# A two-layer decoder on one core: each attention head's keys and queries laid into their own 32 partitions

## The diff under test

Within a group of four heads, head g's three parts of 8 columns now lie in rows 32g to 32g+23. The select matmuls write 128 rows in that layout. The keys are copied once for a group, with no mask, and the causal layer's masking by VectorE is gone. Score and maximum matmuls read 24 to 27 rows of one quadrant. The two rows that carry a head's negated maximum lie in its quadrant: four 128x128 transposes bring them, zeros elsewhere, and VectorE adds the turned bank to the queries. Constant rows come from a bias of the copies instead of DMA. In the cross attentions a maximum step takes one head and two tiles of queries in place of two heads and one tile, and the last 32 keys of the four heads are spread by GpSimd into a masked block of 128 columns, so that one matmul serves them all. The mask of the layer 0 cross attention comes into the keys by one matmul of one row instead of a DMA. The plan's lengths are shortened to match.

```diff
 SK = 154
 SKP = P + 32
-ST = 3 * GH * DH
-MR = ST + 2 * GH
-MK = MR + 1
+HR = 32
+ST = 3 * DH
+MR = ST + 1
+MK = MR + 2
 LSCALE = 1024.0
 MSCALE = 256.0
...
         plan.append((f"{name} tail", 5))
 
-    attention("lin", 9, 1, 16)
+    attention("lin", 7, 1, 16)
     plan.append(("norm 1", 6.2))
-    attention("cross 0", 6, 12, 12)
+    attention("cross 0", 5, 10, 10)
     plan.extend([("norm 2", 6.2), ("unit norm", 4.25), ("logits", 16.1), ("weights", 14), ("slots", 6),
...
@@ -228,7 +224,8 @@
         self.hid = sb(name("hid"), [P, NT, S])
         self.neg_max = sb(name("neg_max"), [P, NG, NT, GH])
         self.m_full = sb(name("m_full"), [P, NT, GH])
-        self.m_parts = sb(name("m_parts"), [P, NT, 2, GH], F16)
+        self.m_parts = sb(name("m_parts"), [P, NT, P], F16)
+        self.m_part = self.m_parts[:, :, :].rearrange("p t (g r) -> p t g r", g=GH)
         self.rden = sb(name("rden"), [P, 2, NT, GH])
         self.heads_1 = sb(name("heads"), [P, NT, D + 1])
         self.heads = self.heads_1[:, :, 0:D]
...
@@ -262,8 +259,6 @@
         self.kp = self.hid
 
 
-        self.k_dense = self.pt[:, 1, 0:2, :].rearrange("p a b -> p (a b)").bitcast(F16)\
-            .rearrange("p (g k) -> p g k", g=NG)
         self.disp, self.comb = self.pt[:, 0, :, :], self.pt[:, 1, :, :]
         self.qp, self.qn = self.disp, self.comb
         self.kpre = self.o_sb
...
@@ -599,6 +594,15 @@
                                 .then_inc(w.rstd_ready, 1)
                             npow[0] += 1
 
+                        def spread_rest(a):
+
+                            pool.wait_ge(w.stacked, a.past("stacked") + 2 * NG)
+                            nc.gpsimd.tensor_tensor(w.k_rest[:, :, :, :],
+                                                    w.k_st[:, :, P:SKP].unsqueeze(2).to_broadcast([P, NG, GH, HR]),
+                                                    quadmask[:, :].unsqueeze(1).unsqueeze(3).to_broadcast([P, NG, GH, HR]),
+                                                    ALU.mult).then_inc(w.k_spread, 1)
+
+                        _, cross0, cross1, *_ = attentions(w)
                         x = w.x[:, :, 0:D]
                         yield at("lin select")
...
@@ -677,9 +685,12 @@
                             if i < 2:
                                 pe.wait_ge(w.split, a.past("split") + i + 1)
                             n, hi, lo, sel = (a.nk, w.k_hi, w.k_lo, select) if keys else (S, w.q_hi, w.q_lo, select_q)
-                            out = bank[take_bank("select", i)][0:ST, 0:n]
+                            out, masked = bank[take_bank("select", i)][:, 0:n], keys and a.kind == "cross_key"
                             mm(out, sel[:, 0, G, :], hi[:, 0:n], start=True, stop=False)
-                            mm(out, sel[:, 1, G, :], lo[:, 0:n], start=False, stop=True).then_inc(w.selected, 1)
+                            last = mm(out, sel[:, 1, G, :], lo[:, 0:n], start=False, stop=not masked)
+                            if masked:
+                                last = mm(out, mask_row[:, :], w.bias_k[:, :], start=False, stop=True)
+                            last.then_inc(w.selected, 1)
 
                         def max_step(n):
 
@@ -689,24 +700,27 @@
                             out = bank[take_bank("max", n)]
                             if a.self_keys:
                                 qt, g = i // GH, i % GH
-                                mm(out[:, 0:a.nk], w.q_st[0:ST, G, qt * P:(qt + 1) * P], w.k_st[0:ST, G, g, 0:a.nk],
+                                r = slice(HR * g, HR * g + MR)
+                                mm(out[:, 0:a.nk], w.q_st[r, G, qt * P:(qt + 1) * P], w.k_st[r, G, 0:a.nk],
                                    start=True, stop=True).then_inc(w.max_scored, 1)
                                 return
 
-                            qt, g = i // 2, 2 * (i % 2)
-                            out, K = out[:, 0:2 * SKP].rearrange("p (j k) -> p j k", j=2), a.rows(False)
-                            last = mm(out, w.q_st[0:K, G, qt * P:(qt + 1) * P], w.k_st[0:K, G, g:g + 2, 0:SKP],
-                                      start=True, stop=a.kind == "cross_key")
+                            q2, g = i // GH, i % GH
+                            r = slice(HR * g, HR * g + MR)
+                            for j in range(2):
+                                qt = 2 * q2 + j
+                                last = mm(out[:, j * SKP:(j + 1) * SKP], w.q_st[r, G, qt * P:(qt + 1) * P], w.k_st[r, G, 0:SKP],
+                                          start=j == 0, stop=True, skip_group_check=True)
                             if a.kind == "cross_full":
-                                last = mm(out, bigeye[:, :], bias_q[:, qt, :].unsqueeze(1).to_broadcast([P, 2, SKP]),
-                                          start=False, stop=True)
+                                last = mm(out[:, 0:2 * SKP].rearrange("p (j k) -> p j k", j=2), bigeye[:, :],
+                                          bias_q[:, 2 * q2:2 * q2 + 2, :], start=False, stop=True, skip_group_check=True)
                             last.then_inc(w.max_scored, 1)
 
                         def turn_max(G):
                             k = take_bank("turn", G)
                             pe.wait_ge(w.m_parts_ready, a.past("m_parts") + G + 1)
                             for qt in range(NT):
-                                last = tr(w.bank16[k][ST:MR, qt * P:(qt + 1) * P], w.m_parts[:, qt, :, :], eye16[:, :])
+                                last = tr(w.bank16[k][:, qt * P:(qt + 1) * P], w.m_parts[:, qt, :], eye16[:, :])
                             last.then_inc(w.m_turned, 1)
 
                         def score(G, tile):
@@ -717,25 +731,21 @@
                                     pe.wait_ge(w.m_rows, a.past("m_rows") + G + 1)
                                 else:
                                     pe.wait_ge(w.stacked, 2 * G + 2)
-                                    pe.wait_ge(w.k_masked, G + 1)
-                            K = a.rows(True)
                             if a.self_keys or tile < GH:
                                 kt, g = divmod(tile, GH)
                                 lo = kt * P if a.kind == "causal" else 0
-                                out = bank[k]
-                                last = mm(out[:, lo:S], w.k_st[0:K, G, g, kt * P:(kt + 1) * P], w.q_st[0:K, G, lo:S],
+                                out, r = bank[k], slice(HR * g, HR * g + (MK if a.has_max else ST))
+                                last = mm(out[:, lo:S], w.k_st[r, G, kt * P:(kt + 1) * P], w.q_st[r, G, lo:S],
                                           start=True, stop=a.kind != "cross_full")
                                 if a.kind == "cross_full":
                                     last = mm(out, bigeye[:, :], bias_kq[:, 0, :], start=False, stop=True)
                             else:
 
-                                for g in range(GH):
-                                    out = w.p[32 * g:32 * g + 32, k, :]
-                                    last = mm(out, w.k_st[0:K, G, g, P:SKP], w.q_st[0:K, G, :], start=True,
-                                              stop=a.kind != "cross_full")
-                                    if a.kind == "cross_full":
-                                        last = mm(out, bigeye[0:32, 0:32], bias_kq[0:32, 1, :], start=False, stop=True,
-                                                  tile_position=(0, 32 * g))
+                                if G == 0:
+                                    pe.wait_ge(w.k_spread, 1 if a.kind == "cross_key" else 2)
+                                last = mm(bank[k], w.k_rest[:, G, :, :], w.q_st[:, G, :], start=True, stop=a.kind != "cross_full")
+                                if a.kind == "cross_full":
+                                    last = mm(bank[k], bigrep[:, :], bias_kq[0:HR, 1, :], start=False, stop=True)
                             last.then_inc(w.scored, 1)
 
                         def weigh(u):
...
@@ -1032,24 +1042,17 @@
                         def stack_rows(i):
                             G, keys = i // 2, i % 2 == 0
                             act.wait_ge(w.selected, a.past("selected") + i + 1)
-                            if keys and a.kind == "causal":
-
-                                copy(w.k_dense[0:ST, G, :], w.bank[a.bank_of("select", i)][0:ST, :]).then_inc(w.stacked, 1)
-                                return
-                            if not keys:
-                                copy(w.q_st[0:ST, G, :], w.bank[a.bank_of("select", i)][0:ST, :]).then_inc(w.stacked, 1)
-                                return
-                            for g in range(GH):
-
-                                last = actv(w.k_st[0:ST, G, g, 0:a.nk], w.bank[a.bank_of("select", i)][0:ST, 0:a.nk], ACT.Identity,
-                                            scale=colmask[0:ST, g:g + 1])
-                            last.then_inc(w.stacked, 1)
```

(61 more changed lines are left out.)

56 lines of the change are left out of this document (29 added, 27 removed).

## What the kernel has to compute

```python
# causal linear attention of layer 0
q = relu(q) + 1e-6; k = relu(k) + 1e-6
kv = cumsum(einsum('bhld,bhle->bhlde', k, v), axis=2)
out = einsum('bhld,bhlde->bhle', q, kv) / maximum(einsum('bhld,bhld->bhl', q, cumsum(k, axis=2)), 1e-6)
# cross attention on 154 context rows: one mask over keys (layer 0), one over queries and keys (layer 1)
scores = einsum('bhqd,bhkd->bhqk', q * 8 ** -0.5, k)
attn = softmax(where(mask == 0, -inf, scores)); out = einsum('bhqk,bhkd->bhqd', attn, v)
# last sublayer: encoder layers with unmasked self attention over 512 keys, top 2 of 4 by a gate, per batch
top = top_k(mean(x) @ gate_w.T + gate_b, 2)
out = sum(gate[e] * encoder_layer(x, weights[e]) for e in top)
```

## Where the time went without the edit

| quantity | value |
|---|---|
| time, median of 3 | 1650.08 us |
| span of the profiled execution | 1640.2 us |
| PE (TensorE matmul) busy | 1349.0 us, 82% |
| DVE (VectorE) busy | 953.0 us, 58% |
| ACT (ScalarE) busy | 800.4 us, 49% |
| POOL (GpSimd) busy | 85.7 us, 5% |

### One profiled run, no edit

The page is one execution under the profiler, slowest core; times in us unless marked ns, Lnnn a source line. Parts: engine busy times, 40 slices in busy tenths (PEclk is TensorE's granted clock), DMA queues, the critical chain, the costliest instruction groups (busy, mean ns, idle before and its releaser), DMA issues. The chain is left out here.

```text
span 1640.2 us, 19847 instructions
## 1 busy us (share of the span) xinstructions
PE 1349.0 (82%) x7204; PEld 590.3 (36%) x7204; DVE 953.0 (58%) x2544; ACT 800.4 (49%) x1598; POOL 85.7 (5%) x81
## 2 busy tenths in 40 slices
PE   5687778988986899789948877798798789977995
PEld 4433323645323223422333332364542322242223
DVE  2376833246516883788458674514562588469846
ACT  0185532323333676458617654133243358745872
POOL 0001000001000000100010000000100100020002
PEclk9999998998997899989978989799899789988998
DMA  6100000000002000100010000000000200010000
GB/s 143 32 1 1 1 1 0 1 1 0 1 0 71 0 1 1 52 0 1 1 43 5 1 1 1 0 1 1 1 1 1 71 0 1 1 52 0 1 1 13
DMA packets 14224, 20.83 MB, mean 13 GB/s; under 512 B 3817, under 2 KB 10477, under 8 KB 13849
## 3 DMA queue, kind: packets, MB, share of 16 engines
q1 hardware_dynamic: 14121, 19.49, 4.4%
HBM read 18.41 MB, written 1.05 MB: 12 GB/s over the span
## 5 line engine op out<-in xcount | busy, mean ns | idle before, releaser
L1060 ACT ACTIVATE pt<-psum 128x512 f32<-128x512 f32 x672 | 365.3, 606 | 252.1 <-PE psum L726 153.1
L1213 DVE TENSOR_REDUCE neg_max<-psum 128x1 f32<-128x512 f32 x512 | 324.7, 686 | 60.6 <-PE psum L692 57.9
L726 PE MATMUL psum<-q_st,k_st 104*128 104x512 f16 (+4 forms) x896 | 289.9, 369 | 13.8 <-ACT pt L1058 4.3
L760 PE MATMUL psum<-pt,v 128*32 128x512 f32 (+3 forms) x2048 | 252.1, 566 | 6.7 <-DVE pt L1241 5.7
L692 PE MATMUL psum<-k_st,q_st 96*128 96x512 f16 x512 | 200.6, 419 | 25.3 <-ACT q_st L1040 14.4
L726 PEld LDWEIGHTS psum<-q_st,k_st 104*128 104x128 f16 (+2 forms) x896 | 81.7, 98 | 183.6 <-DVE neg_max L1213 62.3
L1217 DVE TENSOR_REDUCE neg_max<-psum 128x2 f32<-128x320 f32 x256 | 113.2, 487 | 46.4 <-PE psum L701 34.2
L1044 ACT ACTIVATE k_st<-psum,colmask 96x160 f16<-96x160 f32 (+1 forms) x256 | 116.2, 535 | 43.3 <-PE psum L682 42.8
L598 POOL TENSOR_TENSOR rstd<-var,half 128x4 f32<-128x4 f32 x44 | 45.5, 1034 | 1383.6 <-DVE var L1290 1383.6
L692 PEld LDWEIGHTS psum<-k_st,q_st 96*128 96x128 f16 x512 | 51.2, 102 | 136.6 <-ACT pt L1060 34.1
L1058 ACT COPY pt<-psum 128x512 f32<-128x512 f32 (+3 forms) x256 | 91.5, 504 | 12.5 <-PE psum L726 12.5
(11 more groups left out here) (216 smaller groups left out, 1801.1 us busy)
## 6 DMA issues: line engine op xcount, KB each, us to landing
ew<-in_ew SPq DMA_DIRECT2D x8, 578.0 KB, 3.7
er<-in_er SPq DMA_DIRECT2D x8, 448.0 KB, 4.5
ew<-in_ew SPq DMA_DIRECT2D x8, 193.0 KB, 2.5
x_T<-in_x_T SPq DMA_DIRECT2D x4, 256.0 KB, 3.1
x<-in_x SPq DMA_DIRECT2D x4, 256.0 KB, 3.7
out<-x SPq DMA_DIRECT2D x4, 256.0 KB, 2.3
w_a<-in_w_a SPq DMA_DIRECT2D x1, 768.0 KB
rows<-in_rows SPq DMA_DIRECT2D x1, 576.0 KB
```

The costliest lines, as they stand in the source:

```text
L726: last = mm(out[:, lo:S], w.k_st[0:K, G, g, kt * P:(kt + 1) * P], w.q_st[0:K, G, lo:S], start=True, stop=a.kind != "cross_full")
L760: last = mm(w.p[32 * g:32 * g + 32, 3, lo:S], w.v[k0:k1, kt, c:c + 32], w.pt[k0:k1, u % 2, 0 if rest else g, lo:S], start=kt == 0, stop=kt ...
L1060: actv(w.pt[:, u % 2, g, :], bank, ACT.Exp).then_inc(w.weighted, 1)
L1213: V.tensor_reduce(w.neg_max[:, G, qt, g:g + 1], w.bank[a.bank_of("max", n)][:, 0:a.nk], AX.X, ALU.max, negate=True).then_inc(w.reduced, 1)
```

## Forecast, written ahead of the run

No engine was taken to bound the whole span; TensorE bound the expert groups and VectorE the expert maxima. Terms 26 + 5 + 15 - 8 - 3 = 35 us took 1650 to 1615 us, range 1575 to 1648.

## Timing with the edit

The kernel now needs 10.5% more time.

The changed kernel takes 1817.2 us, median of 4 (1814.59 to 1839.31), against 1650.39 us: a ratio of 1.1045, 95% interval 1.098 to 1.1109. It is 10% slower, 167 us, where 35 us less was forecast.

What follows compares the result with a forecast made beforehand.

Steps and rivals of the forecast that it cites:

- the strongest way to slower: Expert groups: narrow matmuls or a less busy TensorE pull the clock to half speed, about 1670 us; chance of slower 0.11.
- the four stretches of expert groups: Two experts in each of two rounds, 164 us in all, which would grow by a third at half clock.
- the overlap: Expert groups: neighbouring matmuls in different quadrants overlap, so VectorE's 33 of 41 us binds; up to 28 us, counted as 15.
- the maxima are bound by VectorE: Expert maxima before the groups: VectorE busy 35.85 of 41 us, with reductions of 686 ns that stay.
- Copies of keys: After selects, three of four ScalarE key copies go, 26 us; in the causal layer 64 VectorE copies go, 5 us.
- 26 + 5 - 8 - 3 = 20: Gains from key copies, less 8 us for adding maxima back and 3 us for two short cross maxima matmuls replacing one.
- The addition of the maxima: Negated maxima return by 128x512 additions from PSUM instead of 8x512 copies: 64 cost 16 us more, half on the path, 8 us.

## Afterwards

### Why the prediction was wrong

The main cause: the score and maximum matmuls now work on 24 to 27 of the array's 128 rows, and TensorE's clock is granted at half speed for long stretches, even where TensorE is busy throughout. With those matmuls put back on all 128 rows, and nothing else changed (so that heads were summed instead of kept apart), the kernel took 1566.7 us instead of 1817.2, and its mean granted clock was 0.94 instead of 0.75. The narrow rows therefore cost 250 us, whatever their overlap gave back included. A version that also keeps the heads apart, with masked copies written by VectorE, took 1610.7 us at a clock of 0.93, so the summing of heads is not what brought the time back.

- The step that failed first is the clock. The forecast's sum took it as it was, 1.00 in the expert groups, and kept its fall as the strongest way to slower, within a chance of 0.11 and with a time of 1670 us. It fell to 0.65 in the expert groups and 0.50 in the expert maxima (0.85 before).
- The price of that way was also too small. It counted the four stretches of expert groups at 41 us each, 164 us, and a third of them. The groups are longer than the one window that was read (in the second round of the kernel before, 1.00 from 1341 to 1423 us), at half clock a unit of them (four scores, the four maxima beside them, and the matmuls with the values) grew from 3.09 to 4.39 us, which is more than a third, and the loss is in every attention: in the second round cross 1 went from 113.9 to 144.7 us and the experts from 172.3 and 178.9 to 197.3 and 194.0. With narrow rows in the expert layers alone the kernel took 1658.5 us, 1658.5 - 1566.7 = 92 us of the 250; the other layers have the rest, some 160 us, if the layers add up.
- The second step that failed is the overlap, counted as 15 us of gain at full clock. Neighbours in different quadrants do overlap, but where the clock was full it gained nothing: such a unit took 3.08 us, against 3.09 us before (lines below). After a burst of overlapped matmuls TensorE stood still for 0.56 us, waiting for a reduction of VectorE, and VectorE for 0.60 us, waiting for a maximum; neither engine was the bound. The forecast had set VectorE's busy time as the new limit and put these waits at nothing. With all heads in one quadrant, so that nothing overlapped, a unit took 3.08 us at full clock too, and 5.39 us at half. So only at the low clock did overlap help: with one quadrant the kernel took 1882 us in its shortest execution, 65 us more than the change, and up to 1943 us in others.
- It was taken that the maxima are bound by VectorE, whose reductions stay. At half clock they are less so: VectorE's idle time before reductions over 512 keys went from 60.6 to 115.3 us, nearly all of it ended by the maximum matmuls.
- Copies of keys: 26 and 5 us were counted for their removal. ScalarE's busy time on masked or biased keys fell from 116.2 to 45.8 us and VectorE's 17.8 us went. With all rows at work the kernel was 78 us faster than before, where the sum without overlap has 26 + 5 - 8 - 3 = 20. Nearly half of it, 19 of 40 us in the second round, lies in the second cross attention (113.9 to 95.0 us), where the change also altered the maxima and the last 32 keys. The parts were not separated, nor was the share of the clock, 0.94 against 0.92. And 44 us of the 78 go back for the masks that 128 rows need.
- The addition of the maxima was priced at 686 ns. It took 416 ns, less than the copy of 429 ns: the 8 us for it did not arise.
- The plan's lengths do not matter: with the old ones the kernel took 1815.7 us.

The trace shows the overlap and both levels of the clock. TensorE's timeline of the kernel after in two units of the first round, the first at the high and the second at the low level, and of the kernel before (start, length, instruction):

```profile
857.31 1.07 PE L770 MATMUL psum<-pt,v 128*32 128x512 f32 x8
858.30 0.39 PE L704 MATMUL psum<-k_st,q_st 25*128 25x512 f16 x1
858.31 0.39 PE L738 MATMUL psum<-q_st,k_st 27*128 27x512 f16 x1
858.32 0.38 PE L704 MATMUL psum<-k_st,q_st 25*128 25x512 f16 x1
...
859.48 0.39 PE L738 MATMUL psum<-q_st,k_st 27*128 27x512 f16 x1 [0.56 <-DVE neg_max L1206]
...
860.39 1.07 PE L770 MATMUL psum<-pt,v 128*32 128x512 f32 x8
```

```profile
651.21 1.94 PE L770 MATMUL psum<-pt,v 128*32 128x512 f32 x8
653.08 0.60 PE L704 MATMUL psum<-k_st,q_st 25*128 25x512 f16 x1
...
655.60 1.94 PE L770 MATMUL psum<-pt,v 128*32 128x512 f32 x8
```

```profile
748.08 1.07 PE L760 MATMUL psum<-pt,v 128*32 128x512 f32 x8
...
751.17 1.06 PE L760 MATMUL psum<-pt,v 128*32 128x512 f32 x8
```

At 2.4 GHz the eight records of four value matmuls last 1.07 us, at 1.2 GHz 1.94 us, and the step from one such unit to the next is 860.39 - 857.31 = 3.08 us at the high level and 655.60 - 651.21 = 4.39 us at the low one. In the kernel before it was 751.17 - 748.08 = 3.09 us. The value matmuls were not changed; they pay for the clock that the scores lost.

That the row count acts on the clock can be read from a program that ran TensorE alone, in one execution, with nothing to wait for. At 10.00 of 10 us busy it was granted 0.50 (1.2 GHz) on one 32-row quadrant and 1.00 (2.4 GHz) on 64, 96 or 128 rows, and 1.00 on four quadrants in turn. Whether TensorE has an instruction under way is thus not what decides; how many of its rows work does, in these blocks. In the kernel the narrow matmuls do not run four at a time without a pause: three banks go round, and after a burst comes the wait shown above. That this is how the two come together is argued from these numbers and was not tried by itself. The Trainium skill, "TensorE: Matmul & The Clock Gate", section "What's actually happening", says that the gate's ratio is set by how busy the array has been recently; the trace of before agrees in its own way (0.85 at 36.70 of 41 us busy, 1.00 at 40.15), but the kernel after does not, if busy is what the profile calls busy: cross 1 ran at 0.66 with TensorE busy for 131.83 of 144.70 us.

The same page, section "Part 3: Packing small matmuls — row/col tiling", gives 3.07 times for four tiles of 32 rows and 512 columns. Alone, TensorE did 4.0 times here, 192 against 48 in 10 us. Neither says what the clock will do in a kernel with waits, and that was what mattered.

Wide maxima alone gave back 104 us, wide scores alone 86, and both 250. Part of the difference is the change between few rows and all: in both of these kernels the experts' units with nothing else in between were at full clock but took 3.55 us instead of 3.08, some 45 us in all by estimate. The rest stays open. So does what makes the same unit of the changed kernel run at full clock in one stretch and at half in another. In the program that ran TensorE alone, matmuls on 128 rows behind a narrow block still ran at half clock at first, so a low clock does reach into the next stretch; what that costs in the kernel was not measured.

### What to carry to other kernels

Before matmuls are narrowed to a few rows, look at the granted clock of the stretch: where TensorE shares its time with waits, fewer rows per matmul can halve the clock for everything else that it does, and the profile's busy share will not show it. Look also at what releases each matmul: here overlap shortened a burst, and the wait behind it grew by as much. Four quadrants issued back to back did four times the matmuls at full clock when TensorE ran alone; in this kernel, which could not issue them so, it was better to keep the zeros in, and to make the masked copies where they are cheap: 16-bit from SBUF on VectorE at 351 ns each instead of 680 ns from PSUM on ScalarE. That version, all rows with the masks on VectorE, took 1610.7 us, 2.2% less than the kernel before (1645.99 us beside it) and 11% less than the change.

### What the runs showed of the hardware beyond what was expected

- Alone, TensorE was granted 0.50 on matmuls of 32 rows in one quadrant though busy 10.00 of 10 us. It fell there from 1.00 at 198 us, with the block begun before 194 us, stayed at 0.50 to the block's end, and held it over the first matmuls on 128 rows behind it, until 262 us.
- What counts is the rows that a matmul reads, zeros included: with masked keys, zero in three quarters of the rows, the mean clock was 0.92 in the kernel before and 0.93 with the masks on VectorE.
- Zero weights of 128 rows and 128 columns after each 32-row matmul did not lift the clock: 0.50 in the program that ran TensorE alone, 0.65 over the kernel.
- Float16 matmuls of 512 columns that change between 32 and 128 rows step by about 0.32 us each at full clock, like after like by about 0.22 us (32 against 48 in 10 us; 1422.34 to 1422.67 us with wide maxima and narrow scores).
- While GpSimd wrote masks, VectorE's products of 128x128 float32 from two tiles in SBUF went from 290 to 431 ns, while its products with one operand in PSUM stayed at 291 ns. The Trainium skill, "SBUF — State Buffer", section "Who interferes with whom", says that an instruction of VectorE with two SBUF inputs contends with one of GpSimd that reads SBUF; the numbers agree.
